# Tensor product pass of a four-layer graph network: one more wait of TensorE in each pair

## What was changed

Ahead of each share of mixing TensorE also waits until ScalarE has copied the sums of the pair that TensorE has just done, those of the present group. The products, their order and their buffers stay as they were.

```diff
@@ -2964,6 +2964,7 @@
             def body(g):
                 for q in range(PAIRS):
                     sums(g, q)
+                    pe.wait_ge(part_taken[q], START + g.k + 1)
                     mix(g.near(-1), q)
                     if q == 1:
                         place_sums(g.near(-2))
```

## The computation

```python
seg = jnp.einsum('uvw,ijk,eui,evj->ewk', weights[k], _W3J[k], x1s, x2s, optimize='optimal') * _NORM[k]
out = out.at[:, e:f].add(seg.reshape(E, mo * (2 * lo + 1)))
...
summand = _tensor_product(x[i], edge_attr, [w0, w1, w2, w3, w4])
out = jax.ops.segment_sum(summand, j, num_segments=x.shape[0])
return out / float(np.sqrt(NUM_NEIGHBORS))
```

## The kernel as it stood

| | us |
|---|---|
| median of 3 runs (lowest to highest) | 5879.15 (5873.31 to 5882.37) |
| profiled execution, its own time | 5877.58 |
| its span in the profile | 5875.8 |
| TensorE busy, whole span | 4186.8 (71%) |
| GpSimd busy, whole span | 4038.9 (69%) |
| GpSimd gathers of the tensor pass (1568), busy and idle before | 1485.1 and 497.0 |
| mean granted TensorE clock, whole span | 0.773 |

### One profiled run, no edit

The page is one execution under the profiler, slowest core; times in us unless marked ns, Lnnn a source line. Parts: engine busy times, 40 slices in busy tenths (PEclk is TensorE's granted clock), DMA queues, the critical chain, the costliest instruction groups (busy, mean ns, idle before and its releaser), DMA issues. The chain is left out here.

```text
span 5875.8 us, 96914 instructions
## 1 busy us (share of the span) xinstructions
PE 4186.8 (71%) x26948; PEld 3493.6 (59%) x26948; DVE 2547.2 (43%) x8219; ACT 2398.3 (41%) x5946; POOL 4038.9 (69%) x4120
## 2 busy tenths in 40 slices
PE   3289997466666666666665777777777777659995
PEld 2157664466566565565564666666666766546664
DVE  4899665222122122122135555555555555542224
ACT  0635554221121121121135676676676676420113
POOL 0167776677777777777756777777777777547774
PEclk7589998677777787787776777677677677669998
DMA  3134444222222222222222333333333333255552
GB/s 58 43 105 150 165 159 134 65 56 57 57 56 57 57 56 57 57 56 57 57 52 69 84 77 84 84 77 84 85 77 84 84 77 84 57 172 171 171 171 71
DMA packets 363837, 510.14 MB, mean 87 GB/s; under 512 B 200192, under 2 KB 258774, under 8 KB 352657
## 3 DMA queue, kind: packets, MB, share of 16 engines
q0 software_dynamic: 129536, 268.78, 18.0%
q1 hardware_dynamic: 234137, 239.31, 13.3%
HBM read 416.50 MB, written 91.05 MB: 86 GB/s over the span
## 5 line engine op out<-in xcount | busy, mean ns | idle before, releaser
L3165 POOL DMA_INDIRECT rows_l<-table,idx_l x1568 | 1503.1, 959 | 512.9 <-issue 467.8
L2794 POOL DMA_INDIRECT rows_l<-table,idx_l x1568 | 1485.1, 947 | 497.0 <-issue 477.8
L1481 POOL DMA_INDIRECT rows_l<-table,row_idx x896 | 948.2, 1058 | 300.7 <-issue 271.9
L2935 PE MATMUL ps_l<-hoty_l,rows_l 128*128 128x144 f32 x3136 | 727.6, 367 | 335.7 <-DMA rows_l<-table,idx_l 279.6
L2815 ACT COPY agg_l<-ps_l 128x288 f32<-128x288 f32 x784 | 313.1, 399 | 1549.7 <-PE ps_l L2935 1549.7
L3452 PE MATMUL p_sum_l<-wrow_l,hot_l 128*128 128x136 f32 x3136 | 711.3, 397 | 283.2 <-ACT hot_l L3537 282.6
L3452 PEld LDWEIGHTS p_sum_l<-wrow_l,hot_l 128*128 128x128 f32 x3136 | 651.6, 297 | 348.7 <-issue 224.1
L2935 PEld LDWEIGHTS ps_l<-hoty_l,rows_l 128*128 128x128 f32 x3136 | 553.6, 239 | 418.5 <-DMA rows_l<-table,idx_l 266.6
L2861 DVE TENSOR_TENSOR hoty_l<-p_hot_l,y_l 128x1152 f32<-128x1152 f32 x196 | 266.1, 1358 | 914.3 <-PE ps_l L2935 802.5
L2950 PE MATMUL pm_l<-w_mix,agg_l 128*128 128x128 f32 x3528 | 640.9, 319 | 0.4 <-ACT msg_l L2826 0.4
L2950 PEld LDWEIGHTS pm_l<-w_mix,agg_l 128*128 128x128 f32 x3528 | 592.5, 237 | 7.3 <-ACT msg_l L2826 0.5
(11 more groups left out here) (564 smaller groups left out, 7027.4 us busy)
## 6 DMA issues: line engine op xcount, KB each, us to landing
rows_l<-table,idx_l POOLq DMA_INDIRECT x3136, 2.5
e_l<-in_edge_attr SPq DMA_DIRECT2D x196, 256.0 KB
counts_table<-x_nodes SPq DMA_DIRECT2D x22, 1568.0 KB
x_nodes<-counts_table SPq DMA_DIRECT2D x22, 1568.0 KB
counts_table<-h_nodes SPq DMA_DIRECT2D x21, 1568.0 KB
h_nodes<-counts_table SPq DMA_DIRECT2D x21, 1568.0 KB
rows_l<-table,row_idx POOLq DMA_INDIRECT x896
raw_l<-in_edge_attr SPq DMA_DIRECT2D x49, 144.0 KB
```

The source lines that it names most:

```text
L1481: pool.indirect_dma_start(out=rows[:, slot, j, :], out_offset=None, in_=table, in_offset=bass.IndirectOffsetOnAxis(ap=what[:, j:j + 1], ax ...
L2794: pool.indirect_dma_start(out=rows[:, u, j, :], out_offset=None, in_=table, in_offset=bass.IndirectOffsetOnAxis(ap=idx[:, u, j:j + 1], axi ...
L2935: last = nc.tensor.matmul(ps[q][:, at:at + Y * RANGE], rows[:, u, 2 * q + i, :], hoty[:, s, 2 * q + i, :, :].rearrange("p c d -> p (c d)") ...
L3165: pool.indirect_dma_start(out=rows[:, u, j, :], out_offset=None, in_=table, in_offset=bass.IndirectOffsetOnAxis(ap=idx[:, u, j:j + 1], axi ...
```

## Timing with the edit

New time over old: 1.0747, so slower.

The kernel after the change takes 6316.69 us (median of 8 runs, 6314.2 to 6321.23) against 5877.71 us before, measured beside it (5873.31 to 5883.8): 439 us more, a ratio of 1.0747 with a 95% interval of 1.0735 to 1.0759.

A forecast was written before the change was run, and what follows sets the result against it. GpSimd was taken to set the pace at 10.1 us a group; with gaps and a high clock a third of the time, TensorE needs about 10.5. Over 196 groups that adds some 90 us: 5970 us, range 5875 to 6290.

The forecast's parts named there:

- GpSimd sets the pace and TensorE has slack: In the pass, GpSimd's gathers with idle time take 10.1 us a group; TensorE has the slack of four row buffers.
- the full row buffers: In the pass, the path by which a lagging TensorE delays GpSimd: some 90 us more if the high clock holds a third.
- What the gap adds to a pair: Copy and handovers between sums and mixing: 0.7 us more at the high clock; some 3.0 us a pair at the low.
- The estimate for a group at the low clock: TensorE's group in the pass, with the three-product pair and the placing: 12.9 us, against GpSimd's 10.1.
- a clock that hardly ever rises: Case for the pass in which the high level hardly ever comes: 12.9 us a group, 550 us more.
- the clock high for about a third of the time: TensorE's clock in the pass: high level for 0.32 of the time, about 10.5 us a group, some 90 us more.

## Looking back

### Why the prediction missed

The change made TensorE wait for ScalarE's copy of each pair's sums ahead of its share of mixing, and the kernel went from 5877.71 to 6316.69 us. The prediction was slower, 5970 us with a range of 5875 to 6290; the direction was right, the size far too small (92 us forecast, 439 measured), and the time lies above the range.

**The main cause.** The gap in every pair keeps TensorE at its lower clock for the whole pass (granted clock 0.50 from 1086 to 3479 us, against 0.78 before), and with the low clock and the gaps together TensorE needs 12.2 us a group where GpSimd's gathers need 10.0. Over 196 groups that is about 431 us; from the first copy to the last mixing product the pass grew by 438.9 us, the whole loss. The number that shows it: with the wait kept in all four pairs of a group and two meaningless products put into each gap, the clock was 0.90 in the pass and the kernel took 5864.56 us, as the kernel before beside it (5867.74 us), although TensorE had more to do and the mixing still waited for the copy.

**Neither half does it alone.** At the high clock a pair with the gap took 1.69 us, in a kernel with two such waits in a group, under the 2.5 us in which GpSimd gathers a pair. At the low clock without the four gaps of 0.83 us a group would take 12.2 - 3.3 = 8.9 us, under the 10.0. That is an estimate, as no run held the clock low without gaps. The traces bear out what a gap costs at the low clock: a pair that also holds attribute transposes took 3.45 us with the gap (kernel after) and 2.58 us without (kernel before), from sums to sums:

```profile
2024.65 1.33 PE L2935 MATMUL ps_l<-hoty_l,rows_l 128*128 128x144 f32 x4
...
2028.10 1.33 PE L2935 MATMUL ps_l<-hoty_l,rows_l 128*128 128x144 f32 x4
```

```profile
2011.28 1.33 PE L2935 MATMUL ps_l<-hoty_l,rows_l 128*128 128x144 f32 x4
...
2013.86 1.33 PE L2935 MATMUL ps_l<-hoty_l,rows_l 128*128 128x144 f32 x4
```

**GpSimd sets the pace and TensorE has slack, the prediction said: right for before.** That is also why nothing between one and three waits in a group was to be seen (5866.95, 5866.36 and 5871.9 us): the gaps went into the slack. After the change GpSimd stood idle for 904.6 us between its gathers instead of 497.0, and the longest of its waits was 3.4 us instead of 0.3: the full row buffers that the prediction named as the path.

**What the gap adds to a pair: right at the high clock, a bit large at the low one.** At the high clock 0.7 us more was forecast, and 1.69 - 0.94 = 0.75 us came. The forecast of 1.8 to 1.9 us a pair started from 1.16 us, a pair that also holds the placing product; the 1.69 us is a pair without it. At the low clock about 3.0 us was forecast and 2.67 measured: the mixing with its weight load took 1.01 us in all (2014.15 to 2015.16), where 1.0 and another 0.2 had been added. The estimate for a group at the low clock, 12.9 us, came out 0.7 us above the 12.2 measured. For a clock that hardly ever rises 550 us more were named, and 439 came.

**The step that failed: the clock high for about a third of the time.** The prediction saw that the clock decides and that the gaps would make the high level rarer, and then took 0.32 of the time at the high level, about 10.5 us a group, with nothing to show for that share. It was none: 0.50 throughout the pass, 12.2 us a group. In the trace of the kernel before, a rise (0.50, 0.83 and 1.00 in steps of 2.5 us from 2012.5 to 2020 us) came while TensorE caught up without gaps, and with a gap in each pair no such stretch was left. Asking for it would not have settled the matter alone, though: with one pair in four left without a gap the clock still rose, to a mean of 0.73. The range also stopped at 6290 us, though the text's own case of a clock that never rises stood at some 6430 us.

The Trainium skill, page "TensorE: Matmul & The Clock Gate", section "What's actually happening", says that "the default state is throttled, and activity releases the throttle". The traces agree on the first half: the pass begins at the low level (0.50 in its first windows after the change). On the second they set a limit: with a gap in each pair 498 busy us in 600 did not release the clock, and with the gaps filled 484 in 600 went with a clock of 0.90.

**The stall, not the instruction.** With the same number of waits, each for the copy of the pair before, which was over, the kernel took 5868.51 us against 5867.74 us of the kernel before beside it.

**What stays open.** Putting one such product into each gap instead of two also brought the time back (5868.92 us, clock 0.84). Whether the length of each gap or the share of idle time holds the clock down is not shown.

### What to carry to other kernels

An engine with slack can lose it all at once: price a new stall on TensorE at both clock levels, and take the low level for the whole stage as a case of its own wherever nothing read shows that the clock still rises with the stall in place. Here that case decided: 12.2 us a group at the low clock with gaps against 10.0 us of the engine that set the pace. Where a dependence can be met one pair later, so that the wait finds it done, it was free here (5868.51 us). A stall that has to stay was made harmless with filling work (5864.56 us), for which this stage had room.

### What the runs showed of the hardware that was not expected

The kernel with the long idle times kept more of the high clock than the one with short regular ones. The kernel before stood idle up to 7.5 us at once for its attributes (309.4 us in 45 waits between 1200 and 3000 us), was busy for 399 us in 600, and had a mean clock of 0.78. In the changed kernel TensorE never waited over 0.9 us between 1200 and 3400 us, was busy for 498 us in 600, and stayed at 0.50.

The passage from one to the other is sharp. With three gaps in a group the mean clock was 0.73, with four it was 0.50; with four gaps half filled it was 0.84, with four filled 0.90 (each between 1200 and 1800 us). TensorE was busier in the kernels with filling products than in the one before, and its clock higher.

Busy time misleads as well: TensorE's rose from 4186.8 to 4887.9 us with the same 26948 matmuls. Each was slower at the low clock, and a gap adds to it too: four mixing matmuls behind a gap are recorded with 1.23 us, four without one with 1.06 us at the same low clock.
